# Mixture of experts inside a fused network: the first product of each tile turned round, its weights copied to a fixed buffer, the loops over tiles unrolled

## The edit

W1 of a tile's expert, together with b1 in four extra columns, is copied by VectorE into one of three fixed buffers (stage_w1). The first product becomes four products with a block of W1 as the stationary operand and the transposed input as the moving one, so that its result is already transposed. ScalarE computes Gelu in four pieces of 128 columns with b1 as its per-partition bias, straight from the product's bank. turn_h and the addition of b1 are gone. The copy of the transposed input moves from ScalarE to VectorE. All loops over tiles are unrolled, with one load of expert numbers for 12 tiles.

```diff
 # VectorE
-            def add_bias(tg, v, e, first):
-                dve.wait_ge(up_done, tg + 1)
-                ...
-                nc.vector.tensor_tensor(h_pre[:, v, :], ps[:, v, :], b1e[:, bass.ds(e * F, F)],
-                                        ALU.add).then_inc(biased, 1)
+            def stage_w1(tg):
+                if tg % PER_LOAD == 0:
+                    load_experts(dve, e_regs, tg, known)
+                if tg >= U:
+                    dve.wait_ge(gelu_done, tg - U + 1)
+                nc.vector.tensor_copy(w1s[:, tg % U, :],
+                                      w1e[:, bass.ds(known[tg] * W1C, W1C)]).then_inc(w1_staged, 1)
+            def copy_x(tg):
+                dve.wait_ge(x_turned, tg + 1)
+                if tg >= U:
+                    dve.wait_ge(up_done, tg - U + 1)
+                nc.vector.tensor_copy(x_T[:, tg % U, :], ps[:, 7, 0:D]).then_inc(x_copied, 1)
+            def finish_rows(tg):
+                v = tg % U
                 dve.wait_ge(down_done, tg + 1)
+                if tg >= U:
+                    dve.wait_ge(y_stored[v], 16 * (tg // U))
+                nc.vector.tensor_tensor(y_out[:, v, :], ps[:, 6, 0:D], b2e[:, bass.ds(known[tg] * D, D)],
                                         ALU.add).then_inc(y_done, 1)
+            stage_w1(0)
+            copy_x(0)
+            for tg in range(TOTAL + 2):
+                if tg >= 2:
+                    finish_rows(tg - 2)
+                if tg + 1 < TOTAL:
+                    stage_w1(tg + 1)
+                    copy_x(tg + 1)
+                for n in range(2):
+                    g = tg - MIX_AT[n]
+                    if g == 0:
+                        dve.wait_ge(picked_done[n], 16 * TOP * SIZES[n])
+                    if 0 <= g < SIZES[n]:
+                        mix(n, g, 1)
 # ScalarE
-                nc.scalar.activation(h_T[:, v, :], ps[:, 3 + v, :], ACT.Gelu).then_inc(gelu_done, 1)
+            def gelu_of(tg):
+                v = tg % U
+                act.wait_ge(up_done, tg + 1)
+                if tg >= U:
+                    act.wait_ge(down_done, tg - U + 1)
+                for j in range(J):
+                    last = nc.scalar.activation(h_T[:, v, j * P:(j + 1) * P], ps[:, v, j * P:(j + 1) * P], ACT.Gelu,
+                                                bias=w1s[:, v, F + j:F + j + 1])
+                last.then_inc(gelu_done, 1)
 # TensorE
+            def turn_x(tg):
+                v = tg % U
+                pe.wait_ge(x_loaded[v], 16 * (tg // U + 1))
+                if tg:
                     pe.wait_ge(x_copied, tg)
                 nc.tensor.transpose(ps[:, 7, 0:P], x_in[:, v, :], ident[:, :]).then_inc(x_turned, 1)
+            def up(tg):
+                v = tg % U
+                pe.wait_ge(w1_staged, tg + 1)
                 pe.wait_ge(x_copied, tg + 1)
+                if tg >= U:
+                    pe.wait_ge(gelu_done, tg - U + 1)
                 for j in range(J):
+                    last = nc.tensor.matmul(ps[:, v, j * P:(j + 1) * P], w1s[:, v, j * P:(j + 1) * P],
+                                            x_T[:, v, :], start=True, stop=True)
+                last.then_inc(up_done, 1)
+            turn_x(0)
+            for tg in range(TOTAL + 2):
+                if tg + 1 < TOTAL:
+                    turn_x(tg + 1)
+                if tg < TOTAL:
+                    up(tg)
+                if tg >= 2:
+                    down(tg - 2)
```

More of the change, by code:

```diff
@@ L52 @@
 U = 3
-ROUNDS = [n // U for n in SLOTS]
-PER_LOAD = 4
-TABLE = max(SLOTS) + 2 * U - 1
+BASE = [sum(SLOTS[:n]) for n in range(SB + 1)]
+TOTAL = BASE[SB]
+PER_LOAD = 12
+W1C = F + J
+MIX_AT = (82, 99)
 AGG_1 = 0
@@ L70 @@
 PARTS = 3
[L73 to L79, removed]
 def peeled(eng, n, body):
@@ L90 @@
 assert E * GROUPS == P and E * (2 * GROUPS - 1) <= BANK
-assert FIRST[SB] == TILES and all(n % U == 0 and (n // U - 3) % PER_LOAD == 0 and n // U > 3 for n in SLOTS)
+assert FIRST[SB] == TILES
 def build(nc, x, adj, bias_in, bias_out, gate_w_in, gate_b_in, gate_w_out, gate_b_out, loop_gate,
@@ L118, in of_hid @@
             return hid[:, at - n:at]
-        w1e = of_hid(E * F)
+        w1e = of_hid(E * W1C)
         w2e = of_hid(E * F)
-        b1e = of_hid(E * F)
         b2e = of_hid(E * D)
-        h_pre = of_hid(U * F).rearrange("p (u f) -> p u f", u=U)
+        w1s = of_hid(U * W1C).rearrange("p (u f) -> p u f", u=U)
+        sorting = of_hid(3 * F).rearrange("p (u f) -> p u f", u=3)
         h_T = of_hid(U * F).rearrange("p (u f) -> p u f", u=U)
@@ L200, in build @@
         tile_no = sb("tile_no", [1, max(SLOTS)])
-        expert = sb("expert", [1, SB, TABLE], I32)
+        expert = sb("expert", [1, TOTAL], I32)
+        b1T = sb("b1T", [P, E, J])
         ps = ctx.enter_context(nc.psum_tensor("ps", [P, 8, BANK], F32))
@@ L206, in build @@
         mk = [h_T[:, k, :].rearrange("p (g e) -> p g e", e=E) for k in range(3)]
-        run = [h_pre[:, 0, :], h_pre[:, 1, :]]
-        run_table = h_pre[:, 2, :].rearrange("p (t e) -> p t e", e=E)
+        run = [sorting[:, 0, :], sorting[:, 1, :]]
+        run_table = sorting[:, 2, :].rearrange("p (t e) -> p t e", e=E)
         ld_x = [sem(f"ld_x{n}") for n in range(8)]
@@ L226, in build @@
         x_copied = sem("x_copied")
+        ld_b1 = sem("ld_b1")
+        w1_staged = sem("w1_staged")
         up_done = sem("up_done")
-        biased = sem("biased")
-        turned = sem("turned")
         gelu_done = sem("gelu_done")
@@ L312, in build, with block_of @@
         block = ctx.enter_context(nc.Block())
+        def block_of(tg):
+            return max(n for n in range(SB) if BASE[n] <= tg)
         def store_rows(eng, q):
@@ L330, in _ @@
                 sp.dma_start(bp[k:k + 1, :], blp[0:1, k, :]).then_inc(ld_bp, 16)
+            for e in range(E):
+                sp.dma_start(b1T[:, e, :], mb1[e].rearrange("(j p) -> p j", p=P),
+                             allow_slow_non_contiguous=True).then_inc(ld_b1, 16)
             sp.wait_ge(zeros_set, 1)
@@ L342, in _ @@
             for e in range(E):
-                sp.dma_start(w1e[:, e * F:(e + 1) * F], mW1[e]).then_inc(ld_moe, 16)
+                sp.dma_start(w1e[:, e * W1C:e * W1C + F], mW1[e]).then_inc(ld_moe, 16)
             for e in range(E):
@@ L346, in _ @@
                              mW2[e].rearrange("(j p) d -> p j d", p=P)).then_inc(ld_moe, 16)
-            sp.dma_start(b1e, mb1.rearrange("(a e) f -> a (e f)", a=1).to_broadcast([P, E * F])).then_inc(ld_moe, 16)
             sp.dma_start(b2e, mb2.rearrange("(a e) d -> a (e d)", a=1).to_broadcast([P, E * D])).then_inc(ld_moe, 16)
[L350 to L381, removed]
+            def load(tg):
+                n, v = block_of(tg), tg % U
+                if tg == BASE[n]:
+                    sp.wait_ge(scattered[n], 16 * TOP * SIZES[n])
+                if tg >= U:
+                    sp.wait_ge(x_turned, tg - U + 1)
+                t = tg - BASE[n]
+                sp.dma_start(x_in[:, v, :], x_slots[n][t * P:(t + 1) * P, :]).then_inc(x_loaded[v], 16)
@@ L382, in _, with store_y @@
+            def store_y(tg):
+                n, v = block_of(tg), tg % U
+                t = tg - BASE[n]
+                sp.wait_ge(y_done, tg + 1)
+                sp.dma_start(y_slots[n][t * P:(t + 1) * P, :], y_out[:, v, :]).then_inc(y_stored[v], 16)
+            for tg in range(U):
+                load(tg)
+            for tg in range(TOTAL + 2):
+                if tg + U < TOTAL:
+                    load(tg + U)
+                if tg >= 2:
+                    store_y(tg - 2)
             for q in range(STORED_EARLY, GROUPS):
@@ L399, in _ @@
             nc.gpsimd.memset(all_ones[:, :], 1.0).then_inc(consts, 1)
-            nc.gpsimd.memset(expert[:, :, :], 0).then_inc(consts, 1)
+            nc.gpsimd.memset(expert[:, :], 0).then_inc(consts, 1)
             nc.gpsimd.iota(tile_no[:, :], [[1, max(SLOTS)]], base=0, channel_multiplier=0,
@@ L444, in _ @@
                 for u in range(U):
-                    pool.wait_ge(y_stored[u], 16 * sum(ROUNDS[:n + 1]))
+                    pool.wait_ge(y_stored[u], 16 * len(range(u, BASE[n + 1], U)))
                 for g in range(SIZES[n]):
@@ L462, in rank_banks, with load_experts @@
             return (ps[:, 0, 0:BANK // 2], ps[:, 0, BANK // 2:]) if n == 1 else (ps[:, 0, :], ps[:, 1, :])
-        def load_experts(eng, regs, n, i):
-            eng.load(regs, expert[0:1, n, bass.ds(U * i, len(regs))])
-            return [eng.snap(r, min_val=0, max_val=E - 1) for r in regs]
+        def load_experts(eng, regs, at, known):
+            n = min(len(regs), TOTAL - at)
+            eng.wait_ge(experts_known, block_of(at + n - 1) + 1)
+            eng.load(regs[0:n], expert[0:1, at:at + n])
+            known.update({at + k: eng.snap(regs[k], min_val=0, max_val=E - 1) for k in range(n)})
         @block.scalar
@@ L619, in _ @@
             nc.scalar.activation(m2[:, :], m2[:, :], ACT.Exp).then_inc(lg_exp, 1)
```

(127 more changed lines are left out.)

## The program it belongs to

```python
def _L1_ffn_ref(x, Wg, bg, W1, b1, W2, b2):      # E = 8, D = 128, F = 512, all float32
    top_w, top_i = jax.lax.top_k(xf @ Wg + bg, 2)
    top_w = jax.nn.softmax(top_w, axis=-1)
    ...
    for e in range(E):
        h = jax.nn.gelu(xf @ W1[e] + b1[e], approximate=False)
        out = out + w_dense[:, e:e + 1] * (h @ W2[e] + b2[e])
```

## Baseline

| what | us |
|---|---|
| measured time, median of 3 | 1322.03 |
| span of the profiled execution | 1320.4 |
| TensorE busy over the span | 976.5 (74%) |
| VectorE busy over the span | 752.3 (57%) |
| ScalarE busy over the span | 416.9 (32%) |
| first turn_x of the experts starts at | 847.55 |
| last gather in the chain that ended last starts at | 1309.96 |

### Its profile

One profiled execution on the slowest core, in us unless ns is written; L12 is line 12 of the kernel. 1 busy time (PEld: TensorE's weight loads), 2 busy tenths in 40 slices (PEclk: granted clock), 3 DMA queues, 4 the chain that ended last, 5 costly groups with the idle time before them and its releaser, 6 DMA issues.

```text
span 1320.4 us, 26586 instructions
## 1 busy us (share of the span) xinstructions
PE 976.5 (74%) x8347; PEld 701.9 (53%) x8348; DVE 752.3 (57%) x2998; ACT 416.9 (32%) x1405; POOL 298.3 (23%) x292
## 2 busy tenths in 40 slices
PE   0840899987878877776488937388999988889960
PEld 0310677765655655555365334166767756666640
DVE  5889466665646756544574798733333334355325
ACT  0710322223522224422155625132333323323320
POOL 1047000000000000000000001677774067000676
PEclk9975655555555555555589868598999999989985
DMA  6000340000000000000000060133332133111443
GB/s 164 1 0 0 134 179 1 2 2 2 2 1 2 2 2 1 2 2 1 1 0 1 0 207 9 56 97 96 104 103 78 52 88 98 52 43 47 120 128 94
DMA packets 81515, 65.21 MB, mean 49 GB/s; under 512 B 12675, under 2 KB 75014, under 8 KB 80518
## 3 DMA queue, kind: packets, MB, share of 16 engines
q1 hardware_dynamic: 65440, 44.33, 10.8%
q0 software_dynamic: 8192, 16.79, 4.4%
q10 hardware_dynamic: 7782, 2.77, 0.8%
HBM read 30.82 MB, written 33.03 MB: 48 GB/s over the span
## 4 chain that ended last, share of the span: by engine, by line
PE 49%; DVE 20%; issue 9%; ACT 9%; POOL 9%; DVEq 2%; DMA 2%; SPq 1%; ACTq 0%; POOLq 0%
PE ps L1390 13%; PE ps L1557 7%; PE ps L1540 7%; PE ps L1331 4%; PE ps L1548 4%; POOL x_slots L436 4%; ACT T L564 3%; DVE ps L942 3%; DVE ig L939 3%; DVE h_hi L945 3%; ACT ps L570 3%; POOL nrm L448 2%; POOL cols L448 2%; PE ps L1461 2%; PE ps L1438 2%
## 5 line engine op out<-in xcount | busy, mean ns | idle before, releaser
L436 POOL DMA_INDIRECT x_slots<-nrm,slot x128 | 124.0, 969 | 738.3 <-DVE slot L1121 699.9
L1167 DVE TENSOR_TENSOR hid<-ps,hid 128x512 f32<-128x512 f32 x156 | 107.9, 692 | 159.3 <-PE ps L1540 104.1
L1390 PE MATMUL ps<-h_hi,Vp 128*128 128x32 f16 x2295 | 107.8, 190 | 100.7 <-DVE h_hi L945 99.5
L1540 PE MATMUL ps<-hid,x_T 128*128 x312 | 170.6, 630 | 0.1
L1557 PE MATMUL ps<-hid 128*128 x1248 | 167.2, 277 | 2.9 <-DVE y_out L1174 2.9
L1390 PEld LDWEIGHTS ps<-h_hi,Vp 128*128 128x128 bf16 x2295 | 81.2, 105 | 161.3 <-DVE h_hi L945 155.9
L1557 PEld LDWEIGHTS ps<-hid 128*128 128x128 f32 x1248 | 153.6, 194 | 3.7 <-issue 3.7
L633 ACT ACTIVATE hid<-ps 128x512 f32<-128x512 f32 x156 | 93.2, 597 | 187.7 <-PE ps L1548 186.5
L1331 PE MATMUL ps<-cols,Ux 128*128 128x128 f32 x384 | 150.8, 496 | 0.0
L564 ACT ACTIVATE T<-ps 128x64 f32<-128x64 f32 x256 | 57.3, 224 | 255.1 <-PE ps L1390 255.1
L1548 PEld LDWEIGHTS ps<-ident,hid 128*128 128x128 f32 x624 | 77.8, 144 | 99.4 <-issue 70.0
(11 more groups left out here) (212 smaller groups left out, 1453.7 us busy)
## 6 DMA issues: line engine op xcount, KB each, us to landing
x_in<-x_slots SPq DMA_DIRECT2D x156, 64.0 KB
y_slots<-y_out SPq DMA_DIRECT2D x156, 64.0 KB
x_slots<-hid SPq DMA_DIRECT2D x6, 1344.0 KB, 13.0
rows<-x SPq DMA_DIRECT2D x8, 512.0 KB, 10.5
hid<-L_ffn_W SPq DMA_DIRECT2D x16, 256.0 KB, 4.9
out<-rows SPq DMA_DIRECT2D x10, 256.0 KB
hid<-L_ffn_b SPq DMA_DIRECT2D x1, 2048.0 KB, 9.4
x_slots<-nrm,slot POOLq DMA_INDIRECT x128, 2.3
```

Source lines behind the costliest of these rows:

```text
L436: nc.gpsimd.indirect_dma_start(x_slots[n], bass.IndirectOffsetOnAxis(ap=slot[:, k, g:g + 1], axis=0), nrm[:, g, :], None).then_inc(scatter ...
L1167: nc.vector.tensor_tensor(h_pre[:, v, :], ps[:, v, :], b1e[:, bass.ds(e * F, F)], ALU.add).then_inc(biased, 1)
L1390: mm = nc.tensor.matmul(ps[:, bank0 + k, col:col + B], Vp[:, part, k * P:(k + 1) * P], h[:, :], start=False, stop=True, skip_group_check=True)
L1540: nc.tensor.matmul(ps[:, v, :], x_T[:, v, :], w1e[:, bass.ds(e * F, F)], start=True, stop=True).then_inc(up_done, 1)
```

## Measured

Run time went up by 9.2%.

The changed kernel took 1445.53 us (1435.77 to 1447.21, 4 runs) against 1322.12 us: a ratio of 1.0916, 95% interval 1.0883 to 1.0949. It is slower by 123 us.

A forecast was written before the change was run, and what follows sets the result against it. The prediction took TensorE and VectorE alternating without overlap in the experts as the bound: 847.55 + 156 x 3.4 = 1378 us, then about 21 us of gathers and 9 of mixing and storing, making 1408 us; 8 in 10 between 1350 and 1465.

The forecast's parts named there:

- a circle: In the experts, TensorE's next step waits for VectorE's copies of W1 and x, issued behind the bias of down(t-2); 3.4 us a tile.
- The new product: In the experts, without the four transposes of turn_h, TensorE's own work per tile falls to 2.0 us with the first weight load.
- VectorE's handover: Between down's last columns and TensorE's next step: VectorE's start 0.32 us, bias 0.29, W1 0.42, x 0.29, handovers 0.1; 1.4 us.
- the mean per tile: Over the experts' 156 tiles, the period was put at 2.0 + 1.4 = 3.4 us, or slightly more.
- VectorE's loads of expert numbers: On VectorE's queue in the experts, one load takes 1.25 us; in 12 tiles it costs 0.1 us each.
- The start of the stage: The experts' tiles were taken to begin at 847.55 us.
- The tail after the last product: After the experts: block 3's 14 gathers, about 21 us with the store before them, then mixing and storing, another 9.
- The soft spot on the clock: In the experts, TensorE's idle share of 40% may lower its granted clock and lengthen the time; no size given.
- The way to the other side: In the experts, the copy of x doesn't wait for down; TensorE's 2.0 us sets the pace, about 1255 us; chance of faster 0.06.

## Review

### Why the prediction was right, and where its sum was off

**The main cause, as forecast: VectorE's order closes a circle.** The changed kernel is 123 us slower because in every tile TensorE waits for copies that VectorE makes only after it has itself waited for TensorE's last product of the step: 151 waits of mostly 1.14 us. It was forecast that VectorE, which does the bias b2 of down(t-2) first and only then copies W1 and x for tile t+1, would keep TensorE from overlapping anything, since down is the last part of TensorE's step and the next step begins with what needs those copies. The runs show it three ways. With the two copies put ahead of the bias, and nothing else changed, the kernel took 1283.61 us instead of 1445.53, and the period of an undisturbed tile fell from 3.28 to 1.90 us. With the copy of W1 alone put ahead it took 1375.45 us (2.94 us a tile). And the kernel before, with only the copy of x moved from ScalarE to VectorE behind that bias, went from 1322 to 1458.03 us.

**Neither copy is the whole of it.** With the copy of x given back to ScalarE the changed kernel still took 1384.48 us: TensorE then waited 129.0 us for the copy of W1 in its place. A circle opens only when no part of it is left behind down.

**The new product was priced rightly.** Without turn_h, TensorE's part of a tile was put at 2.0 us with its first weight load. It is 1.98 us in the changed kernel (turn_x at 1000.13 to down's last columns at 1002.11), and 1.90 without the circle, against 2.30 in an undisturbed step before. Up as four pieces with a weight block stationary takes 0.9 us, as down does. So all that the change brought besides the circle (product, copies of W1 and unrolling together) is a gain: with the circle open the kernel is 3% faster than the kernel before (ratio 0.9705), even though VectorE then stands still for 24.79 us at tile 99, waiting for the gathers of block 1, and the gathers at the end go on for 49 us after the last product.

**VectorE's handover was a little too long in the sum.** From down's last columns until TensorE's next step it was put at 1.4 us. It measured about 1.3: the 0.33 us until VectorE starts, then 0.97 until turn_x, because successive VectorE instructions overlap. The copy of x started 0.33 us after that of W1, which takes 0.42. The copy of W1 in 0.42 us is itself the figure that a copy of nearly that size within SBUF had; from PSUM 512 columns took 0.69 in two copies of the kernel before, and 0.86 in eight others. The Trainium skill, page "VectorE: DVE Perf Modes", section "Mode 2×_2P — use both read ports for one tensor", says that a float32 copy with one source, all in SBUF, can run at double rate and that PSUM operands can't. The durations here agree in direction; between 0.42 and 0.69 us there is a factor of 1.6.

**The time came out 37.5 us above the 1408 forecast, within the range of 1350 to 1465, and the term that was mis-sized is the mean per tile.** The sum took 3.4 us for each of 156 tiles, 530 us in all. An undisturbed tile took 3.28, which alone makes 512, 19 us less than the sum. But the stage took 558 us, or 3.58 a tile, 46 us above those 512. The two errors ran against each other, so that the stage missed by only 27.7 us; that much of the closeness is luck. Of the 46 us, about 14 are VectorE's loads of expert numbers (12 waits before turn_x of 2.3 to 2.4 us instead of 1.14). They had been priced, at 0.1 us a tile or 16 us, and were then left out of the sum. About 8 are TensorE's own 12 loads, each of which made its tile 0.6 us longer and which had not been priced. About 21 are the clock, which had been named without a figure: its mean of 0.95 over the stage is a mix, in most windows of 10 us it was 1.00, and in a few 0.66 to 0.75. In 16 tiles products ran partly or wholly at the lower level, up to twice as long as in the others, and such a tile took up to 5.05 us instead of 3.28. The last 3 us are scattered. The start of the stage was 2.4 us later than assumed. The tail after the last product was 35.5 us where 30 had been allowed: two of the last gathers took 5.03 and 3.90 us where the others took 0.94, as two had in the kernel before (4.95 and 3.89). The measured time is 1.9 us above the profiled span. 27.7 + 2.4 + 5.5 + 1.9 gives the 37.5.

**The soft spot on the clock was real, some 21 of 558 us.** A lower clock through idle time had been named as what could lengthen the sum. With a third of its time idle in every tile TensorE mostly kept the full 2.4 GHz (windows of 10 us at 1.00), and lost it for some stretches. The Trainium skill, page "TensorE: Matmul & The Clock Gate", section "Part 1: The HAM clock gate (the "warmup" mystery)", describes two states, 1.2 and 2.4 GHz, and idleness as what brings the lower one. The two levels agree with the rows: down took 0.9 us at one and 1.7 at the other. With VectorE's loads of expert numbers taken off the circle, and so without its longer waits, the mean rose to 0.99, TensorE was busy for 19 us less with the same products, and the kernel took 1413.05 us.

**The way to the other side didn't happen.** It was that the engines would drift a step apart and TensorE's 2.0 us alone would set the pace, for about 1255 us. They didn't drift: VectorE went through its instructions in the order given, and the copies stood idle behind the bias in tile after tile (379.7 us of VectorE waiting for down). The Trainium skill, page "Perfetto Trace Analysis", section "Tensor Engine Instruction (MATMUL, LD_WEIGHTS)", calls ScalarE, VectorE and GpSimd "strict FIFO"; the trace agrees. With the copies put ahead of the bias the kernel took 1283.61 us, 29 above that figure. What then stood above TensorE's own pace was a wait of 18.65 us for block 1's scatter, the 24.79 us at tile 99, and a tail of 57.5 us behind the last product in which GpSimd still gathered, where 35.5 us had been enough before the swap.

### What to carry to other kernels

Where two engines hand work back and forth, write one step of each engine's program side by side and ask what the first instruction of the next step waits for. If it stands, in the other engine's program, behind something that waits for the last instruction of this step, the two take turns, however idle both are: here one swap of lines was worth 162 us, and busy shares of 66% and 51% gave no hint of it. Issue what feeds the next step before what cleans up after the last one, and keep register loads out of any such chain.

### What the runs showed of the hardware that had not been expected

A load of 12 expert numbers into registers, harmless where an engine waits anyway, held TensorE for about 1.2 us in the circle. Taking 12 of them off it gave 32 us, more than twice their own time; the larger part came with a higher granted clock (0.99 against 0.95). TensorE kept a granted clock of 1.00 from 1000 to 1100 us of the changed kernel, though it was idle for 1.14 us in every 3.28 us and for 2.32 us at two loads. Where the clock fell, it fell at a load: in the tile after six of VectorE's 12 loads, and at two of TensorE's own. Why the other six left it at 1.00 is left open. And four Gelu instructions of 128 columns with a bias of their own took 1.14 us where one of 512 took 0.60, with no wait of TensorE for ScalarE in the stage.
